# Three tables of 12500 rows picked by one-hot matmuls instead of gathered, and other chunks in the top layer

## The chip, the cores and the metric

The kernel runs on one core of one Trainium2 chip. A core has five engines that matter here: TensorE (PE, matmuls), VectorE (DVE), ScalarE (ACT), GpSimd (POOL, which issues the gathers) and SyncE (SP, which issues most other transfers). Each engine takes its instructions in the order in which they are written, and they hand work to each other by semaphores. The metric is the time of one execution on the device, in microseconds.

## The reference

A recommender's tower. 512 samples have 50 ids each; id f picks a row of 16 numbers from table f. 10 tables have 1000 rows, 13 have 1250, 13 have 12500 and 14 have 125000. All pairs of the 50 rows are multiplied (a gram matrix per sample, 1225 products), and a top of three layers follows:

```
e = jnp.stack([tbl_0[ids[:, 0]], ..., tbl_49[ids[:, 49]]], axis=1)      # 512 x 50 x 16
z = gram(e)[:, i < j]                                                   # 512 x 1225
h = jnp.concatenate([z, dense_ctx], axis=1)                             # 512 x 1241
h = jnp.maximum(h @ W_top1 + b_top1, 0.0)                               # 1241 x 512
h = jnp.maximum(h @ W_top2 + b_top2, 0.0)                               # 512 x 256
y = h @ W_top3                                                          # 256 x 1
```

All of it is float32, and the kernel keeps that precision: a plain fp32 matmul, or an operand split in a rounded part ("hi") and the rest ("lo") that are multiplied apart as fp32r.

## The kernel before, in words

**Rows come in two ways.** The 23 smallest tables (1000 and 1250 rows) are *picked*: the table lies in SBUF as 128 partitions x 8 rows x 16 numbers, the id is divided by 8 (`qh`), the quotient is compared with the partition's number (a one-hot of 128 x 512, line 649 on VectorE, lines 510 and 515 on ScalarE for every third table), two matmuls with the hi and the lo part of the table (line 326) bring the 8 candidate rows into PSUM, VectorE masks the one that the id's remainder names (line 624), and a matmul adds up the mask of six tables at a time (`add_up`, line 340), which ScalarE places in `xt` (lines 524, 527). Tables of 1250 rows reach over 1024, so they have two more matmuls with a second one-hot (`onehot_b`, line 644). Four one-hot buffers (`NOH`) go round.

The other 27 tables are *gathered*: GpSimd issues 108 indirect transfers (line 274), each of which brings 128 rows of 16 numbers to one column group of `emb`. Eight of them make a block of 128 table rows by 8 samples; there are 13 blocks and a half one. Semaphore `gathered[j]` counts block j.

**Steps.** The 512 samples go in 16 steps of 32. Step k takes the gathered rows of its samples out of one or two blocks by a transposing matmul (`turn_step`, line 355), ScalarE copies them into `xt` (line 550), VectorE and ScalarE spread `xt` into a block-diagonal `bd` (lines 665 and 558, double-buffered), TensorE multiplies (`multiply`, lines 452 to 463) into one of two PSUM halves, and ScalarE and VectorE copy the products to `z` (lines 597, 741). For the steps in `EARLY` the turn and the spread of step k + 1 stand ahead of step k's multiply; for the others they stand at the step's beginning.

**The top layer** goes by chunks of steps (`CHUNKS`): 2, 4, 4, 4, 1 and 1 steps. `top1` (lines 384 to 398) has 13 row blocks of w1. For a chunk of 128 samples a block is a plain fp32 matmul; a chunk of 64 or 32 samples has two or four blocks side by side in the array. The chunks in `SPLIT` (2 and 3) take z and w1 split: three fp32r matmuls a block, for which ScalarE makes `z_hi` and `w1_hi` (lines 576, 534) and VectorE `z_lo` and `w1_lo` (lines 721, 631). Then h1 is copied out, turned by four transposes (`turn`, line 407), put through relu (line 689), and multiplied by w2 (`top2`, line 421) and w3 (lines 700 to 705).

**What sets the order.** The lists `middle` and `after` of each engine, written by hand, say which pieces of the top layer stand before and behind each step's multiply. SyncE's queue is in program order too: ids, the broadcast ids, the small tables, and then w1, which lies over the small tables in SBUF and so waits until their last lo part is made (`lo_ready`).

## Time and profile before

| | |
|---|---|
| runs | 170.06, 170.87, 171.35 us, median 170.87 |
| the profiled execution | 170.61 us, span 168.8 us |
| TensorE | 126.8 us busy (75%) |
| VectorE | 81.8 us (48%) |
| ScalarE | 54.7 us (32%) |
| GpSimd | 109.0 us (65%) |
| mean granted clock of TensorE | 0.909 |

The span is what the profiler saw between the first and the last instruction; the device time of the same execution is 1.8 us longer. Shares of busy time are means over three different stretches: the picking (to 41 us), the steps (from 46 us), and what is left when the last rows are there. The granted clock is TensorE's: 1.0 is 2.4 GHz, 0.5 is 1.2 GHz; a value between them is a mean over a stretch that had both.

### The profile page before, as it was taken

Reading aid. Unit: us, or ns where it says so; the run is one execution under the profiler, and the core shown is the slowest. Engines: PE = TensorE matmul, PEld = TensorE weight load, DVE = VectorE, ACT = ScalarE, POOL = GpSimd, SP = SyncE. Lnnn points to the kernel's source line nnn. Section 1 sums busy time; section 2 is a strip of 40 time slices with the busy share of each in tenths; the row PEclk is TensorE's granted clock in tenths of the full one; section 3 lists DMA queues with packets and bytes.
Section 4 is the critical chain, followed back from the end, with each engine's and each line's share of the span. In section 5 each row is a group of like instructions: output and inputs, shape, how many; then the busy total and the mean of one; then the engine's idle time right before and its main releaser. Section 6 shows DMA issues by size and latency. Waiting matters only on the chain.

```text
span 168.8 us, 3770 instructions
## 1 busy us (share of the span) xinstructions
PE 126.8 (75%) x1556; PEld 88.3 (52%) x1556; DVE 81.8 (48%) x203; ACT 54.7 (32%) x121; POOL 109.0 (65%) x112
## 2 busy tenths in 40 slices
PE   0018699998579092694999919578799698999994
PEld 0015337656366060644566715367698488996452
DVE  2048999897474050437607503491261541416233
ACT  3226545522643040433606007530150340304110
POOL 2787877777777777777777777777777777200000
PEclk9999759999999958589699996969999969999999
DMA  6499979940000000000010000000000000000000
GB/s 136 125 343 363 398 223 440 395 107 8 6 13 12 6 8 6 10 12 6 6 12 4 10 8 6 6 6 11 6 12 8 6 10 7 4 4 0 4 0 0
DMA packets 7186, 11.59 MB, mean 69 GB/s; under 512 B 2465, under 2 KB 5121, under 8 KB 6914
## 3 DMA queue, kind: packets, MB, share of 16 engines
q1 hardware_dynamic: 3282, 9.59, 15.6%
q0 software_dynamic: 3456, 0.89, 5.2%
q10 hardware_dynamic: 432, 0.87, 1.8%
q8 instruction: 12, 0.20, 0.5%
q14 instruction: 4, 0.03, 0.1%
HBM read 11.32 MB, written 0.03 MB: 67 GB/s over the span
## 4 chain that ended last, share of the span: by engine, by line
POOL 57%; issue 18%; PE 17%; DVE 3%; DMA 3%; ACT 1%; DVEq 0%; ACTq 0%
POOL emb L274 57%; PE h1p L396 3%; PE h1p L397 2%; PE h1p L398 2%; PE h1p L388 2%; PE gram L388 2%; PE gram L452 2%; DMA emb<-in_table,rows 1%; DMA ids<-in_idx 1%; DVE z_lo L721 1%; PE gram L421 1%; PE h1tp L407 1%; DVE bd L665 1%; PE h2p L421 1%; PE tr L355 1%
## 5 line engine op out<-in xcount | busy, mean ns | idle before, releaser
L274 POOL DMA_INDIRECT emb<-in_table,rows x108 | 108.8, 1007 | 35.7 <-issue 32.6
L665 DVE TENSOR_SCALAR bd<-xt,const 128x200 f32<-128x200 f32 x88 | 23.3, 331 | 34.2 <-ACT xt L550 31.9
L355 PE MATMUL tr<-const,emb 128*128 128x108 f32 x56 | 12.5, 316 | 19.8 <-DMA emb<-in_table,rows 19.3
L388 PE MATMUL h1p<-w,z 128*128 128x512 f32 (+2 forms) x74 | 26.8, 711 | 0.0
L326 PE MATMUL gram<-onehot,hi 128*128 128x512 f32 x23 | 12.1, 524 | 14.2 <-DVE onehot L649 13.1
L355 PEld LDWEIGHTS tr<-const,emb 128*128 128x128 f32 x56 | 9.3, 203 | 25.5 <-DMA emb<-in_table,rows 21.0
L550 ACT COPY xt<-tr 128x108 f32<-128x108 f32 x16 | 4.0, 251 | 55.3 <-PE tr L355 50.3
L452 PE MATMUL gram<-bd,xt 128*32 128x80 f32 x512 | 18.4, 253 | 2.3 <-DVE bd L665 2.3
L624 DVE SCALAR_TENSOR_TENSOR masked<-z,const,gram 128x512 f32<-128x512 uint8 x23 | 16.8, 739 | 2.7 <-PE gram L326 2.7
L452 PEld LDWEIGHTS gram<-bd,xt 128*32 128x32 f32 x512 | 13.2, 118 | 7.3 <-DVE bd L665 3.6
L558 ACT ACTIVATE bd<-xt,const 128x200 f32<-128x200 f32 x40 | 15.9, 453 | 1.4
L457 PE MATMUL gram<-bd,xt 128*32 128x24 f32 (+1 forms) x512 | 16.2, 195 | 0.0
L326 PEld LDWEIGHTS gram<-onehot,hi 128*128 128x128 f32 x23 | 5.2, 228 | 20.4 <-issue 14.5
L457 PEld LDWEIGHTS gram<-bd,xt 128*32 128x32 f32 x512 | 15.8, 120 | 0.0
L388 PEld LDWEIGHTS h1p<-w,z 128*128 128x128 f32 (+2 forms) x74 | 11.7, 236 | 7.1 <-issue 5.7
L741 DVE COPY z<-gram 128x208 f32<-128x208 f32 x16 | 5.9, 369 | 18.2 <-PE gram L463 18.1
L396 PE MATMUL h1p<-w_hi,z_lo 128*128 128x512 f32 x26 | 13.2, 508 | 0.7 <-DVE z_lo L721 0.7
L397 PE MATMUL h1p<-w_lo,z_hi 128*128 128x512 f32 x26 | 11.3, 435 | 0.0
L398 PE MATMUL h1p<-w_hi,z_hi 128*128 128x512 f32 x26 | 11.2, 432 | 0.0
L597 ACT COPY z<-gram 128x208 f32<-128x208 f32 x16 | 5.2, 327 | 16.6 <-PE gram L463 16.5
L326 PE MATMUL gram<-onehot,lo 128*128 128x512 f32 x23 | 10.5, 456 | 0.0
L396 PEld LDWEIGHTS h1p<-w_hi,z_lo 128*128 128x128 f32 x26 | 9.0, 345 | 1.5 <-issue 1.0
(73 smaller groups left out, 168.8 us busy)
## 6 DMA issues: line engine op xcount, KB each, us to landing
z<-scratch SPq DMA_DIRECT2D x3, 768.0 KB, 6.6
emb<-in_table,rows POOLq DMA_INDIRECT x108, 2.3
w<-in_w SPq DMA_DIRECT2D x1, 1536.0 KB, 10.1
w<-in_w SPq DMA_DIRECT2D x1, 1280.0 KB, 6.9
w<-in_w SPq DMA_DIRECT2D x2, 512.0 KB, 3.9
w<-in_tabs SPq DMA_DIRECT2D x1, 896.0 KB, 6.7
w<-in_tabs SPq DMA_DIRECT2D x1, 832.0 KB, 8.2
z<-scratch SPq DMA_DIRECT2D x1, 640.0 KB, 10.7
```

The lines of the kernel that those rows point to most:

```text
L274: pool.indirect_dma_start(out=emb[:, k, o * DIM:(o + 1) * DIM], out_offset=None, in_=table[:, :], in_offset=bass.IndirectOffsetOnAxis(ap=r ...
L326: mm = nc.tensor.matmul(pick[:, g % 4, :], part[:, at, :], moving, start=i == 0, stop=i == len(terms) - 1)
L355: mm = nc.tensor.matmul(tr[:, 0:STEP_ROWS], emb[:, j, :], chosen, start=j == parts[0][0], stop=j == parts[-1][0])
L388: mm = nc.tensor.matmul(h1_of[c][n * w:n * (w + 1), :], z[:, at:at + n, k], w1[:, k, :], start=k < ways, stop=k + ways >= K1 - spare)
L396: nc.tensor.matmul(h1p[:, :], z_lo[:, :, k], w1_hi[:, k, :], start=k == 0, stop=False)
L397: nc.tensor.matmul(h1p[:, :], z_hi[:, :, k], w1_lo[:, k, :], start=False, stop=False)
L398: mm = nc.tensor.matmul(h1p[:, :], z_hi[:, :, k], w1_hi[:, k, :], start=False, stop=k == K1 - 1)
L452: nc.tensor.matmul(pairs_at(k, b, QUAD * t)[:, :, 0:SET], xt[:, k, b, SET * t:SET * t + QUAD], moving[:, :, SET * t:SET * (t + 1)], start= ...
L457: nc.tensor.matmul(pairs_at(k, b, QUAD * q)[:, :, SET:SET + n], xt[:, k, b, SET * t:SET * t + QUAD], moving[:, :, SET * t + c:SET * t + c ...
L558: cp = nc.scalar.mul(bd[:, k % NBD, o, :, :], xt[:, k, :, 0:FIELDS], const[:, C_MASK + o:C_MASK + o + 1])
L624: nc.vector.scalar_tensor_tensor(out=masked[:, g % NMK, :], in0=qh[:, 1, g, :], scalar=const[:, C_H:C_H + 1], in1=pick[:, g % 4, :], op0=A ...
L665: cp = nc.vector.tensor_scalar(bd[:, k % NBD, o, :, :], xt[:, k, :, 0:FIELDS], const[:, C_MASK + o:C_MASK + o + 1], None, ALU.mult)
```

## The change

Three of the 13 tables with 12500 rows are picked instead of gathered, so 24 tables are gathered and 26 picked. 24 x 64 rows are exactly 12 blocks: 96 gathers instead of 108, and no half block. A table of 12500 rows is 12 chunks of 1024 rows and a remainder of 212. A chunk is one one-hot (the id's quotient against the partition's number plus 128 times the chunk) and two matmuls that add to the same PSUM bank; the remainder goes the way of the second part of the tables with 1250 rows. The quotient doesn't fit in 8 bits, so these ids are kept as 16-bit numbers, written to and broadcast from a scratch of their own. One chunk in four has its one-hot from ScalarE. Seven one-hot buffers instead of four go round.

The tables are loaded raw over w1's place (the first behind the small tables, the others over them), cast and subtracted four chunks at a time between the one-hots, and w1's load waits for the last of these subtractions.

In the top layer the chunks are 4, 4, 4, 2, 1 and 1 steps; the first, of 128 samples, is plain, the second and third are split. All the lists `middle` and `after` are new, and `EARLY` is steps 1 to 10.

```diff
-GATHERED = 27
+GATHERED = 24
+MIDS, MID = 3, 12500
+SMALL = SHORTS + LONGS
+CHUNKS_OF = 12
+HOTS = SMALL + MIDS * CHUNKS_OF
-ON_ACT = [g for g in range(PICKED) if g%3==2]
+ON_ACT = [n for n in range(HOTS) if (n % 3 == 2 if n < SMALL else (n - SMALL) % 4 == 3)]
-EARLY = [*range(1, 8), 12]
+EARLY = range(1, 11)
-CHUNKS = [range(0, 2), range(2, 6), range(6, 10), range(10, 14), range(14, 15), range(15, 16)]
+CHUNKS = [range(0, 4), range(4, 8), range(8, 12), range(12, 14), range(14, 15), range(15, 16)]
-SPLIT = [2, 3]
+SPLIT = [1, 2]
-        NOH, NMK = 4, 2 * PER
+        NOH, NMK = 7, 2 * PER
...
+            sp.wait_ge(qm_ready, 2)
+            sp.dma_start(scratch_m.rearrange("(p x) -> p x", p=P), qm16[:, :]).then_inc(qm_written, 16)
...
+            sp.dma_start(raw_mid(0), mids_in[:, 0, :, :]).then_inc(mids_here[0], 16)
...
             sp.wait_ge(lo_ready, 3)
+            for m in range(1, MIDS):
+                sp.dma_start(raw_mid(m), mids_in[:, m, :, :]).then_inc(mids_here[m], 16)
+            sp.wait_ge(mid_lo_ready, 3 * MIDS)
             for i, part in enumerate(PIECES):
...
+            def pick_mid(m):
+                g = SMALL + m
+                pe.wait_ge(masked_ready, g - 3)
+                for c in range(CHUNKS_OF):
+                    n = SMALL + m * CHUNKS_OF + c
+                    hot_here(n)
+                    if c % 4 == 0:
+                        pe.wait_ge(mid_lo_ready, 3 * m + c // 4 + 1)
+                    nc.tensor.matmul(pick[:, g % 4, :], mid_hi[m][:, c, :], onehot[:, n % NOH, :],
+                                     start=c == 0, stop=False)
+                    nc.tensor.matmul(pick[:, g % 4, :], mid_lo[m][:, c, :], onehot[:, n % NOH, :],
+                                     start=False, stop=False).then_inc(chunk_used, 1)
+                extra(g).then_inc(picked, 1)
...
+            middle = {7: [(turn, 0)], 11: [(turn, 1)], 13: [(top1, 2, 12)], 14: [(top1, 3, 10)]}
+            after = {3: [(top1, 0, 0, 2)], 4: [(top1, 0, 2, 6)], 5: [(top1, 0, 6, 12)], 6: [(top1, 0, 12)],
+                     7: [(top2, 0)], 8: [(top1, 1, 0, 6)], 9: [(turn_y, 0), (top1, 1, 6, 12)], 10: [(top1, 1, 12)],
+                     11: [(top2, 1), (top1, 2, 0, 4)], 12: [(turn_y, 1), (top1, 2, 4, 12)],
+                     13: [(turn, 2), (top1, 3, 0, 6), (top2, 2), (top1, 3, 6, 10)],
+                     14: [(turn_y, 2), (turn, 3), (top1, 4), (start_with_bias,), (top2, 3), (turn, 4)],
+                     15: [(top1, 5), (turn_y, 3), (turn, 5), (top2, 4), (turn_y, 4)]}
...
+            for n in range(SMALL, HOTS):
+                m, c = divmod(n - SMALL, CHUNKS_OF)
+                if n in ON_DVE:
+                    one_hot(n)
+                if m == 0 and c in (2, 5):
+                    mask(SMALL - 2 + (c == 5))
+                elif m and c == 2:
+                    mask(SMALL + m - 1)
+                if c % 4 == 3 and m + 1 < MIDS:
+                    rest_of_mid(m + 1, c // 4)
```

VectorE at the end of the picking. Line 649 is a one-hot, 644 the second one-hot of the tables with 1250 rows, 624 a mask, 665 the spread of steps 0 and 1. Before:

```order
L644 TENSOR_SCALAR onehot_b<-qb,const 32x512
L649 TENSOR_SCALAR onehot<-z,const 128x512
L624 SCALAR_TENSOR_TENSOR masked<-z,const,gram 128x512 x3
L665 TENSOR_SCALAR bd<-xt,const 128x200 x11
L741 COPY z<-gram 128x208
```

The same place now (lines 743, 753 and 725 answer to 649, 644 and 624; line 760 is the subtraction of four chunks; the rows go from table 22 to the first table's eighth chunk):

```order
L753 TENSOR_SCALAR onehot_b<-qb_m,const 128x512
L743 TENSOR_SCALAR onehot<-z,const 128x512
L725 SCALAR_TENSOR_TENSOR masked<-z,const,gram 128x512
L760 TENSOR_TENSOR lo<-w,hi 128x512
L743 TENSOR_SCALAR onehot<-qm,const 128x512 x3
L725 SCALAR_TENSOR_TENSOR masked<-z,const,gram 128x512
L760 TENSOR_TENSOR own_lo<-w,own_hi 128x512
L743 TENSOR_SCALAR onehot<-qm,const 128x512 x2
L725 SCALAR_TENSOR_TENSOR masked<-z,const,gram 128x512
L743 TENSOR_SCALAR onehot<-qm,const 128x512
L760 TENSOR_TENSOR own_lo<-w,own_hi 128x512
```

Between the last small table and the spread there are now 27 one-hots, 6 subtractions and the masks.

VectorE around steps 6 and 7 (lines 797, 873, 732, 821 and 853 are the spread, z's copy, w1's difference, the relu of h1 and z's difference). Before, where chunk 2 is split behind step 9:

```order
L741 COPY z<-gram 128x208
L721 TENSOR_TENSOR z_lo<-z,z_hi 128x416
L721 TENSOR_TENSOR z_lo<-z,z_hi 128x624 x2
L631 TENSOR_TENSOR w_lo<-w,w_hi 128x512 x3
L665 TENSOR_SCALAR bd<-xt,const 128x200 x5
```

Now, where chunk 1 is split behind step 7:

```order
L732 TENSOR_TENSOR w_lo<-w,w_hi 128x512 x3
L797 TENSOR_SCALAR bd<-xt,const 128x200 x6
L821 TENSOR_SCALAR h1t<-h1tp 128x512
L873 COPY z<-gram 128x208
L732 TENSOR_TENSOR w_lo<-w,w_hi 128x512 x4
L853 TENSOR_TENSOR z_lo<-z,z_hi 128x416
L853 TENSOR_TENSOR z_lo<-z,z_hi 128x624 x2
```

The differences of w1, which were spread over steps 3 to 9, now stand behind steps 3 to 7, and the relu stands behind three of them and four more stand ahead of z's difference.

TensorE from step 14's second half of the top layer to step 15 (line 471 turns h1, 452 and 448 are `top1`, 485 `top2`, 494 turns y, 424 turns a step). Before, step 15 was turned directly behind chunk 3's last block:

```order
L398 MATMUL h1p<-w_hi,z_hi 128x512
L355 MATMUL tr<-const,emb 128x108
L360 MATMUL tr<-const,emb 64x108
L361 MATMUL tr<-const,emb 64x108
L439 MATMUL gram<-b,ones 64x256
L407 MATMUL h1tp<-const,h 128x128 x4
```

Now:

```order
L471 MATMUL h1tp<-const,h 128x128 x4
L452 MATMUL h1p<-w,z 32x512 x4
L448 MATMUL h1p<-w,z 32x128 x4
L452 MATMUL h1p<-w,z 32x512 x8
...
L485 MATMUL h2p<-w,h1t 64x256 x4
L471 MATMUL h1tp<-const,h 128x128 x4
L424 MATMUL tr<-const,emb 128x96
```

Chunk 4 (step 14 alone), the second layer of chunk 3 and the turn of chunk 4 now stand ahead of step 15.

## Rows read from the trace of the kernel before

**Rows 1.** The page's chain that ended last, shares of the span by engine.

```profile
POOL 57%; issue 18%; PE 17%; DVE 3%; DMA 3%; ACT 1%; DVEq 0%; ACTq 0%
```

**Rows 2.** Timeline of GpSimd: start us, us, engine, line, operation, count, idle before.

```profile
3.50 1.07 POOL L274 DMA_INDIRECT emb<-in_table,rows  x1 [3.06 <-DVE rows L605]
...
128.84 0.94 POOL L274 DMA_INDIRECT emb<-in_table,rows  x1 [0.30 <-issue]
...
143.94 0.94 POOL L274 DMA_INDIRECT emb<-in_table,rows  x1 [0.30 <-issue]
```

**Rows 3.** The chain of waits in order of time: start us, us, what.

```profile
128.84 2.39 DMA emb<-in_table,rows
```

**Rows 4.** Waits of TensorE, 45 to 131 us: total us, times, longest us.

```profile
PE tr L355 <- DMA emb<-in_table,rows: 19.3, 8, 4.5
```

**Rows 5.** Timeline of the picking, 25 to 42 us.

```profile
25.85 0.39 PE L326 MATMUL gram<-onehot,hi 128*128 128x512 f32 x1
26.08 0.39 PE L326 MATMUL gram<-onehot,lo 128*128 128x512 f32 x1
...
27.93 0.48 DVE L649 TENSOR_SCALAR onehot<-z,const 128x512 fp32r<-128x512 uint8 x1
...
28.33 0.74 DVE L624 SCALAR_TENSOR_TENSOR masked<-z,const,gram 128x512 f32<-128x512 uint8 x1
...
32.03 0.74 ACT L510 ACTIVATE apart<-z,const 128x512 f32<-128x512 uint8 x1
...
33.39 0.71 ACT L510 ACTIVATE apart<-z,const 128x512 f32<-128x512 uint8 x1
...
38.56 0.47 DVE L649 TENSOR_SCALAR onehot<-z,const 128x512 fp32r<-128x512 uint8 x1
...
41.10 0.40 PE L326 MATMUL gram<-onehot_b,lo 128*128 128x512 f32 x1
```

**Rows 6.** Timeline, casts and differences of 128x512, two in a row.

```profile
80.35 1.12 ACT L534 CAST w_hi<-w 128x512 fp32r<-128x512 f32 x2
...
81.50 1.34 DVE L631 TENSOR_TENSOR w_lo<-w,w_hi 128x512 fp32r<-128x512 f32 x2
```

**Rows 7.** Timeline, steps 0 to 2: first multiply, the turn behind it, a spread.

```profile
45.97 0.35 PE L452 MATMUL gram<-bd,xt 128*32 128x80 f32 x8 [1.72 <-DVE bd L665]
...
47.04 0.69 PE L355 MATMUL tr<-const,emb 128*128 128x108 f32 x4
...
48.06 1.61 DVE L665 TENSOR_SCALAR bd<-xt,const 128x200 f32<-128x200 f32 x6 [0.31 <-ACT xt L550]
```

**Rows 8.** DMA issues, w1's largest part: count, KB, us from issue to landing.

```profile
w<-in_w SPq DMA_DIRECT2D x1, 1536.0 KB, 10.1
```

**Rows 9.** Timeline of TensorE, pieces of the top layer.

```profile
86.60 1.94 PE L421 MATMUL h2p<-w,h1t 128*64 128x256 f32 x8
...
89.60 2.90 PE L388 MATMUL h1p<-w,z 128*128 128x512 f32 x6
...
139.94 0.62 PE L396 MATMUL h1p<-w_hi,z_lo 128*128 128x512 f32 x1 [0.66 <-DVE z_lo L721]
...
143.20 0.59 PE L355 MATMUL tr<-const,emb 128*128 128x108 f32 x4
...
155.98 1.97 PE L388 MATMUL h1p<-w,z 128*32 128x512 f32 x16
```

**Rows 10.** Timeline, turn of h1, z's difference, last copy of y.

```profile
133.43 0.66 PE L407 MATMUL h1tp<-const,h 128*128 128x128 f32 x4 [0.79 <-DVE h L674]
...
137.72 2.07 DVE L721 TENSOR_TENSOR z_lo<-z,z_hi 128x416 fp32r<-128x416 f32 x3 [0.72 <-ACT z_hi L576]
...
166.86 0.35 DVE L713 COPY emb<-h2p 1x192 f32<-1x192 f32 x1 [0.36 <-PE h2p L430]
```

**Rows 11.** Windows: stretch, length, busy us of each engine, granted clock, DMA share, GB/s.

```profile
111.00:114.00 3.00, 3.00 (x8) 2.63 (x9) 2.97 (x8) 1.42 (x4) 2.09 (x4) 0.50 0.08 6
134.60:136.60 2.00, 1.95 (x69) 1.89 (x69) 0.59 (x1) 0.33 (x1) 1.39 (x3) 0.52 0.07 12
```

More of the change, by code:

```diff
@@ L247, in turned_at @@
             n = samples(*GROUPED[i])
-            at = 256 + (P if i == len(GROUPED) - 1 else 0)
+            at = 256 + (samples(*GROUPED[i - 1]) if i == len(GROUPED) - 1 else 0)
             return h2p[0:1, at:at + n]
@@ L271, in _ @@
             for k in range(BLOCKS):
-                for o in range(GROUPS if k < FULL else GROUPS // 2):
+                for o in range(GROUPS):
                     n = k * GROUPS + o
@@ new lines, in extra @@
+            def extra(g):
+                b = g - SHORTS
+                pe.wait_ge(onehot_b_ready, b // 4 + 1)
+                pe.wait_ge(lo_ready, 3)
+                nc.tensor.matmul(pick[:, g % 4, :], hi[:, SMALL + b, :], onehot_b[:, b // 4 % 2, :], start=False, stop=False)
+                return nc.tensor.matmul(pick[:, g % 4, :], lo[:, SMALL + b, :], onehot_b[:, b // 4 % 2, :],
+                                        start=False, stop=True)
+            def pick_rows(g):
+                hot_here(g)
+                pe.wait_ge(lo_ready, 1 if g < 9 else 2)
@@ L325, in pick_rows @@
-                for i, (part, at, moving) in enumerate(terms):
-                    mm = nc.tensor.matmul(pick[:, g % 4, :], part[:, at, :], moving,
-                                          start=i == 0, stop=i == len(terms) - 1)
-                mm.then_inc(picked, 1)
+                    mm = extra(g)
+                mm.then_inc(picked, 1)
+            def pick_mid(m):
[11 more added lines that the diff above has]
+                extra(g).then_inc(picked, 1)
@@ L467, in _ @@
             for g in range(PICKED):
-                pick_rows(g)
+                if g < SMALL:
+                    pick_rows(g)
+                else:
+                    pick_mid(g - SMALL)
                 if g % PER == 1 and g > PER:
@@ L632, in split_w1, with one_hot @@
                                             ALU.subtract).then_inc(w1_lo_ready, 1)
-            for g in range(PICKED):
+            def one_hot(n):
+                if n >= SMALL + NOH:
+                    dve.wait_ge(chunk_used, n - SMALL - NOH + 1)
+                elif n >= NOH:
+                    dve.wait_ge(picked, n - NOH + 1)
+                m, c = divmod(n - SMALL, CHUNKS_OF)
+                ids_of, own = (qh[:, 0, n, :], C_Q) if n < SMALL else (qm[:, m, :], C_QM + c)
+                nc.vector.tensor_scalar(onehot[:, n % NOH, :], ids_of, const[:, own:own + 1], None,
+                                        ALU.is_equal).then_inc(onehot_dve, 1)
@@ new lines, in one_hot_b, with rest_of_mid @@
+            def one_hot_b(b):
+                if b >= 2:
+                    dve.wait_ge(picked, SHORTS + 4 * (b - 1))
+                if b == 0:
+                    dve.wait_ge(qb_here, 64)
+                ids_of, own = (qb[:, b, :], C_QB) if b < QB else (qb_m[:, :], C_QB + 1)
+                nc.vector.tensor_scalar(onehot_b[:, b % 2, :], ids_of, const[:, own:own + 1], None,
+                                        ALU.is_equal).then_inc(onehot_b_ready, 1)
+            def rest_of_mid(m, q):
+                dve.wait_ge(mid_hi_ready, 3 * m + q + 1)
+                part = slice(4 * q, 4 * q + 4)
+                nc.vector.tensor_tensor(mid_lo[m][:, part, :], raw_mid(m)[:, part, :],
+                                        mid_hi[m][:, part, :].bitcast(fp32), ALU.subtract).then_inc(mid_lo_ready, 1)
@@ L753 @@
     order = field_order(sizes)
-    assert [sizes[f] for f in order[:PICKED]] == [SHORT] * SHORTS + [LONG] * LONGS
+    assert [sizes[f] for f in order[:PICKED]] == [SHORT] * SHORTS + [LONG] * LONGS + [MID] * MIDS
     ids = np.asarray(inputs["ids"])
@@ L761, in by_gather @@
     def by_gather(rows):
[L762 to L764 removed]
+        return rows.reshape(BLOCKS, P, GROUPS).transpose(1, 0, 2).reshape(P, -1)
     idx = np.ascontiguousarray(np.stack([by_gather(mine), by_gather(begin)], axis=1)).astype(np.int32)
     picked_ids = np.ascontiguousarray(
[L769 removed]
+        ids.reshape(LOCALS, GROUPS, FIELDS)[..., order[:PICKED]].transpose(2, 1, 0))
+    mid_ids = np.ascontiguousarray(picked_ids[SMALL - 1:].reshape(P, -1))
+    picked_ids = np.ascontiguousarray(picked_ids[:SMALL].reshape(P, -1))
     tabs = np.zeros((P, TABS, LOW * DIM), np.float32)
+    mids = np.zeros((P, MIDS, CHUNKS_OF, LOW * DIM), np.float32)
     for g, f in enumerate(order[:PICKED]):
[L772 removed]
+        wide = np.zeros(((CHUNKS_OF + 1) * P * LOW, DIM), np.float32)
         wide[:sizes[f]] = tables[f]
[L774 to L775 removed]
+        wide = wide.reshape(CHUNKS_OF + 1, P, LOW * DIM)
+        last = 1
+        if g < SMALL:
+            tabs[:, g] = wide[0]
+        else:
+            mids[:, g - SMALL] = wide[:CHUNKS_OF].transpose(1, 0, 2)
+            last = CHUNKS_OF
         if g >= SHORTS:
             b = g - SHORTS
[L778 removed]
+            tabs[QUAD * (b % 4):QUAD * (b % 4 + 1), SMALL + b] = wide[last, :QUAD]
     dense = np.asarray(inputs["dense_ctx"])
@@ L787 @@
         "picked_ids": picked_ids,
+        "mid_ids": mid_ids,
         "tabs": tabs,
+        "mids": mids,
         "const": constants(),
```

255 lines of the change are left out of this document (146 added, 109 removed).

## Prediction

> **What bounds the kernel now.** I read the chain of waits first: GpSimd's gathers hold 57% of it and "issue", most of it the pause between two gathers, 18% [rows 1]. The gathers in order of time show one stream: from 3.50 to 143.94 us, 0.94 us each and one every 1.25 us (twelve from 128.84 to 143.94), while the last block but the thirteenth's four, block 11, is complete 2.39 us after its last gather began at 128.84, at 131.2 [rows 2, 3]. TensorE waits 19.3 us for gathered blocks between 45 and 131 us [rows 4]. So up to 131 the gathers set the pace; behind them TensorE has 37.6 us left, and there it is mostly TensorE's own work that ends the kernel.
>
> **What the change removes.** Twelve gathers of 1.25 us: 15.0 us of GpSimd. The work now ends with block 11, at 131.2, as above. The loads that are added can slow gathers in the first 65 us (the first one took 1.07 instead of 0.94 [rows 2]); I allow 2 us and put block 11 at 133. If nothing else stood in the way, the last two steps and the top layer behind them would follow at once (rival B).
>
> **What it adds to the picking.** 36 chunks of 1024 rows, each two matmuls on TensorE, 0.23 us from one to the next [rows 5], so 12 x 0.46 + 0.46 for the remainder = 6.0 us a table. VectorE makes 27 of the one-hots: 0.40 us from a one-hot to the instruction behind it, and 0.66 for a mask (0.74 less the 0.08 by which neighbours overlap) [rows 5]; ScalarE makes 9, 1.36 us from one to the next [rows 5]. The split of the three tables is 9 casts on ScalarE (0.56 each) and 9 subtractions on VectorE (0.64: a pair in 1.34 less the overlap) [rows 6]. Three of these subtractions come before the first chunk.
>
> One price is in no row: a one-hot from 16-bit ids. The nearest row is the same instruction from 8-bit ids, 0.40; the upper end is the mask's 0.66, an instruction of the same 512 columns with a second tensor; downwards it could gain no more than 1 us a table, because TensorE's 6.0 us stands there. I take 0.40 and keep the other end as rival C.
>
> The one-hot of table 22 begins at 38.56 today [rows 5]. With the subtractions ahead of it, 1.4 us of them not covered by VectorE's short waits for TensorE, it begins at 40.0, and VectorE comes to the first chunk at 41.7 (0.40 + 0.66 + 0.64). Table one takes it 3 x (1.20 + 0.64) + 2 x 0.66 = 6.8, table two 6.2, so 54.7; ScalarE with 3 x (1.36 + 0.56) = 5.8 a table is beside it. In table three no subtraction is left and TensorE is the slower: 54.8 + 6.0 = 60.8 us, against 41.3 for the last pick now [rows 5]. From there to step 0's multiply it takes 4.67 us now (41.3 to 45.97 [rows 5, 7]); with a last batch of two tables instead of five I take 4.5. **Step 0 starts at 65.3 instead of 45.97.** The added loads, 2.4 MB of tables and the ids, must land before 38 us; the queue issues them from about 13 us on. w1's load is issued after the last subtraction of table two, 54.7, and takes about 10.1 us plus 1.3 to issue [rows 8]: 66, while the top layer first asks for it at 73. Both cost nothing; should either be late, each us shifts the end by one.
>
> **TensorE's work behind step 0**, at full clock: 16 multiplies x 1.07 (45.97 to 47.04 [rows 7]) = 17.1; 15 turns of blocks x 0.3 = 4.5; chunk 0 of the top layer, now 128 samples in plain fp32, 13 x 0.93 (six matmuls are three blocks, 2.90 less the tail [rows 9]) = 12.1; chunks 1 and 2, split, 26 x 0.81 (12 matmuls from 139.94 to 143.20 are four blocks [rows 9]) = 21.1; chunk 3, 64 samples with two blocks side by side, 6.2; chunks 4 and 5, four side by side, 3.15 each (eight blocks in 1.97 [rows 9]) = 6.3; six turns of h1 x 0.6 [rows 10] = 3.5; the second layer 5 x 1.87 [rows 9] = 9.4; y and bias 1.9. Together **82.1 us**. It is the same set as now: the other chunks only change places.
>
> **Its waits.** Nothing waits for gathers: step 10's block is the nearest (block 8, there at about 101, turned at 104). What is late next are the other engines. Steps 0 to 3: VectorE spreads for 1.6 [rows 7] and copies for about 0.4, 2.0 a step against TensorE's 1.4: 2.7 in all. Step 7: relu of chunk 0 stands behind three w1 differences and a spread, 2.1; step 8: top1 of chunk 1 behind four more of them and z's split, 1.7 (the split is 2.07 [rows 10]). Step 11: spread 1.0, z's split of chunk 2 1.35. Step 12: transpose, copy, spread with nothing between, 1.65. Step 13 0.8, step 14 0.6 + 0.9 (z copied, h1 copied, then turned). Step 15 is only begun after chunk 4's turn, relu and spread, 2.3 + 0.4. After chunk 5: 2.1 of hand-overs and 1.95 from the last copy to the end of the span [rows 10]. Together 19.5; and for some eight results that TensorE hands on, whose pipeline runs out 0.1 to 0.2 us behind the next start, 1.3.
>
> So span = 65.3 + 82.1 + 20.8 = 168.2 at full clock. TensorE comes to step 14 at about 143: ten us after block 11 is there. The 15 us are given back in picking and in catching up.
>
> **The clock.** TensorE ran at half clock (1.2 GHz) from 111 to 114 and again from 134.6 to 136.6 [rows 11], where it had just waited only 0.79 us [rows 10] and, a us later, half a us; multiply 13 took 1.9 instead of 1.07 and the work behind it a like amount more. A stretch costs about 1.6 us where TensorE is the bound. Steps 7 and 8 (2.1 and 1.7 of waiting) and 11 to 12 look like that place. I count two: 3.2. Span 171.4. The profiled execution has 1.8 us around its span (170.61 for 168.8) and lies 0.26 under the median of 170.87: **173.4 us**, 1.5% slower.
>
> The Trainium skill, "TensorE: Matmul & The Clock Gate", section "Why this matters for your kernels", ties the loss of full clock to idle gaps between bursts of matmuls and advises dense work. By that rule this schedule, which has only short gaps, keeps 2.4 GHz and gives rival A. The trace agrees only in part: the half clock at 134.6 came after short gaps.
>
> **The rivals.** A measurement of this kernel tells about 1% from no change, that is 169.2 to 172.6.
> - A, not slower: the full clock holds behind step 0, since TensorE has work nearly all the time. Price: the two stretches fall away, 173.4 - 3.2 = 170.2. For it: from 140 to the end the clock is full with waits up to 1 us between. Against it: the half clock at 134.6 [rows 11]. It decides by whether the granted clock falls between steps 7 and 13.
> - B, clearly faster: TensorE catches up by 133 and the gathers bound again. From step 14's turn to the end my sum needs 25.7: 133 + 25.7 + 2.1 = 160.8, or 159 if the gathers aren't slowed. It needs ten us less of waits or work than I count, and I find no row for them.
> - C, much slower: the 16-bit one-hot costs 0.66. Then VectorE bounds all three tables: 9.2 + 8.5 + 6.6 from 41.7, so 66.4 for the last pick instead of 60.8: 179.0. It decides from about 0.45 us a one-hot upwards.
> - D: half clock in four stretches, or picking that interlocks (seven one-hot buffers, three engines at 6 us a table each) and begins step 0 near 68.5: 176.6.
>
> **Chances.** My forecast 0.45 (171.5 to 175.5), A 0.20 (168.6 to 171.8), B 0.06, C 0.10, D 0.19. Range 168.5 to 178.5: it leaves out B, half of C and a little of the rest. Faster by over 1% takes B, a third of A and what there may be in my waits that overlap: 0.18. Within 1%: most of A and a third of my forecast, 0.30. Slower: 0.52.
>
> **What would show it.** Block 11's last gather ends near 130, and TensorE then isn't idle. The last pick ends at 61 and step 0's multiply starts at 65; one-hots from 16-bit ids average under 0.55 us. TensorE's waits for gathered blocks fall from 19.3 to under 3 us. Step 14's turn starts near 143 to 146. The granted clock is half twice behind 65 us. I am wrong if TensorE waits for block 10 or 11, if the last pick is over before 58 or after 64, or if TensorE's time between 65 us and the end is not near 82 of work and 21 of waits.

## The result, and the profile after

The changed kernel takes **173.5 us** (median; 170.8 for the kernel before in the same comparison), a ratio of 1.016 with a 95% interval of 1.011 to 1.021. The profiled execution took 173.31 us, span 171.5 against 168.8. Forecast were 173.4 us and a span of 171.4. Executions of one kernel can fall in a slower state, as one of the changed kernel's four did (178.1 us at a mean granted clock of 0.952 against 0.980); ratios and spans here are those of undisturbed ones.

The granted clock before, in 40 slices of the span:

```profile
PEclk9999759999999958589699996969999969999999
```

Three parts of the page after: the granted clock and the DMA share in 40 slices, and the chain of waits as shares of the span.

```profile
PEclk9999879999999999999999999999999999999699
DMA  5699999600000898000000001000010000000000
...
PE 53%; DVE 25%; DMA 8%; ACT 6%; issue 4%; SPq 2%; DVEq 0%; ACTq 0%
```

GpSimd, 57% of the chain before [rows 1], has left it. TensorE and VectorE hold it now, and the clock has one dip behind the picking, the 6 near the end, where before it had six (from slice 15 on), of which [rows 11] show the last two. TensorE's longest waits from the first multiply to the end (total, times, longest):

```profile
PE gram L516 <- DVE bd L797: 8.1, 8, 2.2
PE h1p L460 <- DVE z_lo L853: 2.9, 2, 1.6
PE h1tp L471 <- ACT h L660: 1.9, 3, 0.9
PE h2p L485 <- DVE h1t L821: 1.1, 1, 1.1
```

The 19.3 us for gathered blocks [rows 4] are gone, and nothing is waited for but results of VectorE and ScalarE, above all the spread (bd). The places where the forecast put numbers, from the timelines of GpSimd and TensorE:

```profile
62.12 0.39 PE L370 MATMUL gram<-onehot_b,lo 128*128 128x512 f32 x1
...
66.79 0.35 PE L516 MATMUL gram<-bd,xt 128*32 128x80 f32 x8 [1.28 <-DVE bd L797]
...
101.42 0.94 POOL L304 DMA_INDIRECT emb<-in_table,rows  x1 [0.30 <-issue]
...
104.84 0.58 PE L424 MATMUL tr<-const,emb 128*128 128x96 f32 x4
...
131.58 0.94 POOL L304 DMA_INDIRECT emb<-in_table,rows  x1 [0.30 <-issue]
...
144.49 0.69 PE L424 MATMUL tr<-const,emb 128*128 128x96 f32 x4
```

The last pick is at 62.12, step 0's first multiply at 66.79. Block 8's last gather begins at 101.42 and block 11's at 131.58; with 2.4 us from issue to landing they are complete at 103.8 and 134.0. Block 8 is turned at 104.84 (step 10), block 11 at 144.49 (step 14). From 66.79 to the end at 171.5 there are 104.7 us.

So the total came out. But two things in it were never told apart: what the picking of three tables does, and what the other chunks and lists do. The experiments start there.

### The profile page after: what moved, and what is told of

It reads as the page before. It is cut to its first block, busy times and chain, and to the rows that moved or that the text cites. A ratio compares the mean times of both kernels' runs of the same rounds, so it can differ in the third digit from the quotient of the medians.

```text
span 171.5 us, 4040 instructions
## 1 busy us (share of the span) xinstructions
PE 135.3 (79%) x1638; PEld 97.3 (57%) x1638; DVE 100.4 (59%) x248; ACT 69.9 (41%) x147; POOL 100.3 (58%) x100
## 4 chain that ended last, share of the span: by engine, by line
PE 53%; DVE 25%; DMA 8%; ACT 6%; issue 4%; SPq 2%; DVEq 0%; ACTq 0%
PE h1p L452 11%; DVE bd L797 6%; DMA w<-in_tabs 5%; PE h1p L460 5%; PE gram L516 4%; PE gram L394 4%; PE h1p L461 4%; PE h1p L462 4%; PE gram L396 3%; DVE masked L725 3%; DVE onehot L743 3%; PE gram L452 3%; DVE w_lo L732 2%; DVE z_lo L853 2%; PE h2p L485 2%
## 5 line engine op out<-in xcount | busy, mean ns | idle before, releaser
L304 POOL DMA_INDIRECT emb<-in_table,rows x96 | 100.1, 1042 | 32.0 <-issue 28.9
L379 PE MATMUL gram<-onehot,hi 128*128 128x512 f32 x23 | 11.9, 516 | 15.2 <-DVE onehot L743 14.6
L516 PE MATMUL gram<-bd,xt 128*32 128x80 f32 x512 | 16.5, 237 | 8.1 <-DVE bd L797 8.1
L452 PE MATMUL h1p<-w,z 128*128 128x512 f32 (+2 forms) x74 | 22.0, 618 | 0.9 <-ACT z L691 0.9
L644 ACT COPY xt<-tr 128x96 f32<-128x96 f32 x16 | 3.9, 241 | 45.1 <-PE tr L424 44.1
L725 DVE SCALAR_TENSOR_TENSOR masked<-z,const,gram 128x512 f32<-128x512 uint8 x26 | 19.0, 737 | 4.2 <-PE gram L370 3.2
L516 PEld LDWEIGHTS gram<-bd,xt 128*32 128x32 f32 x512 | 12.3, 112 | 11.2 <-DVE bd L797 10.3
L521 PE MATMUL gram<-bd,xt 128*32 128x24 f32 (+1 forms) x512 | 14.6, 188 | 0.0
L521 PEld LDWEIGHTS gram<-bd,xt 128*32 128x32 f32 x512 | 13.9, 109 | 0.0
L597 ACT ACTIVATE onehot<-apart 128x512 fp32r<-128x512 f32 x16 | 10.1, 632 | 6.0 <-PE gram L396 4.9
L743 DVE TENSOR_SCALAR onehot<-qm,const 128x512 fp32r<-128x512 uint16 x27 | 11.5, 482 | 0.0
L394 PE MATMUL gram<-onehot,hi 128*128 128x512 f32 x24 | 9.8, 407 | 1.0 <-DVE onehot L743 0.5
```

Of the source, the lines that this page charges most:

```text
L304: pool.indirect_dma_start(out=emb[:, k, o * DIM:(o + 1) * DIM], out_offset=None, in_=table[:, :], in_offset=bass.IndirectOffsetOnAxis(ap=r ...
L379: nc.tensor.matmul(pick[:, g % 4, :], hi[:, g, :], onehot[:, g % NOH, :], start=True, stop=False)
L394: nc.tensor.matmul(pick[:, g % 4, :], mid_hi[m][:, c, :], onehot[:, n % NOH, :], start=c == 0, stop=False)
L452: mm = nc.tensor.matmul(h1_of[c][n * w:n * (w + 1), :], z[:, at:at + n, k], w1[:, k, :], start=k < ways, stop=k + ways >= K1 - spare)
L516: nc.tensor.matmul(pairs_at(k, b, QUAD * t)[:, :, 0:SET], xt[:, k, b, SET * t:SET * t + QUAD], moving[:, :, SET * t:SET * (t + 1)], start= ...
L521: nc.tensor.matmul(pairs_at(k, b, QUAD * q)[:, :, SET:SET + n], xt[:, k, b, SET * t:SET * t + QUAD], moving[:, :, SET * t + c:SET * t + c ...
```

## Experiment 1: the two parts of the change apart

The diff on the changed kernel for old_order_3 (three tables picked, everything of the top layer as before); order_only is its mirror image on the kernel before:

```diff
-EARLY = range(1, 11)
+EARLY = [*range(1, 8), 12]
...
-CHUNKS = [range(0, 4), range(4, 8), range(8, 12), range(12, 14), range(14, 15), range(15, 16)]
-SPLIT = [1, 2]
+CHUNKS = [range(0, 2), range(2, 6), range(6, 10), range(10, 14), range(14, 15), range(15, 16)]
+SPLIT = [2, 3]
...
-            middle = {7: [(turn, 0)], 11: [(turn, 1)], 13: [(top1, 2, 12)], 14: [(top1, 3, 10)]}
+            middle = {8: [(top1, 1, 4, 7)], 9: [(top1, 1, 10, 12)], 10: [(top1, 2, 0, 3)], 11: [(top1, 2, 5, 8)],
...
```

Expected of old_order_3: 

> Three tables picked as in the change, but the top layer's chunks, SPLIT, EARLY and all lists are those of before. Theory P (picking moves step 0 from 46 to 66.8 us, and behind it the NEW lists leave TensorE 21 us of waits, mostly between its pieces): with the old lists the work is the same 82 us, step 0 again starts at 66.8, but the old lists put matmuls between a turn, a spread and a multiply, and their last stretch (from step 14's turn to the end) took 25.6 us with 2.5 us of waits ahead of the end; I expect 10 to 14 us of waits in all, so a span of 160 to 164 and a time of 162 to 166 us. Rival W (the two orders are worth the same, it is TensorE's work and the picking that bound): 173 us, within 1.5. Rival G (gathers bind again as soon as TensorE is quicker): no less than block 11's 133 plus 25.6, a span of 158.6 and a time of 160.4.

Expected of order_only: 

> The kernel before (27 tables gathered, 23 picked) with the new chunks, SPLIT, EARLY and lists alone. Theory P: gathers bind; step 14 now needs block 12, which lands at 141.2 us, and from step 14's turn to the end the new order takes 25.5 at full clock to 27 as measured: a span of 166.7 to 168.2, a time of 168.5 to 170.0 us (0 to 1.4% below before). Rival O (the new lists are slower by themselves, by the waits that they leave): 172 us or more. Rival W: 170.8 us, as before.

Measured: old_order_3 **166.0 us**, ratio to before 0.976 [0.970, 0.983], span 163.1. It is faster than both kernels, at the upper end of what theory P expected, and rival W falls. order_only 182.5 us, ratio 1.069 [1.060, 1.079], span 181.1: here theory P missed by 12 us and rival O holds.

The two parts have opposite signs. Picking three tables instead of gathering them is a gain of 5.7 us of span (168.8 to 163.1); the new chunks and lists cost 8.4 us on top of it (163.1 to 171.5). These are spans of single profiled executions, and that of old_order_3 was the fastest of its four; by the ratios to before (0.976 and 1.016) the gain is 4 us and the cost about 7. Where the 8.4 us lie is told by TensorE's busy time from the first multiply to the end (columns: stretch, length, then busy us and count of TensorE, weight loads, VectorE, ScalarE, GpSimd, granted clock, DMA share, GB/s), first of the changed kernel, then of old_order_3:

```profile
66.79:171.50 104.71, 86.08 (x1402) 66.29 (x1402) 49.04 (x149) 34.00 (x88) 50.19 (x52) 0.98 0.06 9
```

```profile
66.85:163.10 96.25, 86.85 (x1402) 65.82 (x1402) 49.08 (x147) 34.97 (x90) 52.44 (x53) 0.98 0.07 10
```

It is the same 1402 matmuls, the same clock and the same work within 0.8 us. TensorE is idle for 18.6 us in the one and 9.4 in the other. Waits of old_order_3 show what went:

```profile
PE gram L516 <- DVE bd L798: 2.9, 5, 1.3
PE h1p L460 <- DVE z_lo L854: 2.4, 2, 1.6
...
PE tr L424 <- DMA emb<-in_table,rows: 0.7, 1, 0.7
```

The wait for the spread falls from 8.1 to 2.9 us, which is 5.2 of the 9.2; the rest are shorter waits for h1's copy and relu, for z and for z's difference. The old lists put a few blocks of top1 between the turn of a step and its multiply ("middle"), so TensorE has work while ScalarE copies and VectorE spreads. In the new ones that place is mostly empty. (Chunks, `EARLY` and lists were exchanged together, so that this is what fills the waits is read from the traces and was not tested by itself.) The clearest case is step 15 of the changed kernel, where TensorE has nothing between its turn and its multiply:

```profile
155.50 0.36 PE L424 MATMUL tr<-const,emb 128*128 128x96 f32 x2
...
158.08 0.35 PE L516 MATMUL gram<-bd,xt 128*32 128x80 f32 x8 [2.22 <-DVE bd L797]
```

## Experiment 2: two tables picked, 25 gathered

Each order with MIDS = 2 and GATHERED = 25 (100 rows a step, twelve and a half blocks, 100 gathers):

```diff
-GATHERED = 24
+GATHERED = 25
...
-MIDS, MID = 3, 12500
+MIDS, MID = 2, 12500
```

Expected of new_order_2: 

> As the change, but two of the tables with 12500 rows are picked instead of three (25 gathered, 100 gathers, 12 blocks and a half). Theory P: each picked table is 6.0 us of TensorE at the end of picking, so step 0 at 60.8; from there to step 14's turn 77.7 as in the change, so 138.5, after block 11 (133); then 25.5 to 27: a span of 164 to 165.5, a time of 166 to 167.5 us. Rival G (step 14 waited for something other than TensorE, so that an earlier step 0 doesn't move it): 173 us.

Expected of old_order_2: 

> Two tables picked and the old chunks and lists. Theory P: step 0 at 60.8, TensorE would reach step 14 at about 128, so the gathers bind again: block 11 at 132 to 133 plus 25.6: a span of 157.5 to 160, a time of 159.5 to 162 us. Rival W (order is worth nothing): 167 us, as with the new lists.

Measured: new_order_2 174.4 us, ratio 1.026 [1.019, 1.033], span 171.9; old_order_2 173.0 us, ratio 1.018 [1.011, 1.024], span 170.0. My theory missed both, by 7 and by 11 us. I had taken the end to be when TensorE is through with its own work from an earlier start. TensorE did start some six us earlier, and then stood still (TensorE's timeline, new_order_2, then old_order_2):

```profile
92.13 0.75 PE L429 MATMUL tr<-const,emb 128*128 128x100 f32 x2 [5.17 <-DMA emb<-in_table,rows]
```

```profile
122.66 0.75 PE L429 MATMUL tr<-const,emb 128*128 128x100 f32 x2 [4.85 <-DMA emb<-in_table,rows]
```

Step 8 of the one waits 5.17 us for block 7, step 12 of the other 4.85 us for block 10. With three tables picked, 80.4 us stand behind the same step in the new order (changed kernel, step 8's turn at 91.08) and 45.9 us in the old (old_order_3, step 12's turn at 117.23). 92.13 + 80.4 = 172.5, measured 171.9; 122.66 + 45.9 = 168.5, measured 170.0 at a lower mean clock (0.93 against 0.98 over the whole span).

From this comes a law, called T below, to be tested rather than believed: **the end is the latest, over all steps, of (the landing of the last block that this step's turn needs) + (what the lists leave behind that turn).** By it the changed kernel has 66.7 us behind step 10's turn and only 1.0 us of slack there (103.8 against 104.84), not the ten us that the prediction found at step 14.

## Experiment 3: later gathers, at two places

Eight spare gathers, 10 us of GpSimd, into a tile that nobody reads; delay_front has them ahead of block 0, delay_late ahead of block 9, and delay_old ahead of block 0 in the old order:

```diff
             for k in range(BLOCKS):
+                for o in range(GROUPS if k == 0 else 0):
+                    pool.indirect_dma_start(
+                        out=spare[:, o, :], out_offset=None, in_=table[:, :],
+                        in_offset=bass.IndirectOffsetOnAxis(ap=rows[:, o:o + 1], axis=0)).then_inc(spared, 16)
```

Expected of delay_front: 

> The changed kernel with eight spare gathers (into a tile that nobody reads) ahead of block 0, so every block lands 10.0 us later: block 8 at 113.8, block 11 at 144.0. Theory T (what counts is step 10's turn: it needs block 8, there 1.0 us before it is turned, and 66.7 us stand behind it): span 113.8 + 0.1 + 66.7 = 180.6, time 182.5. Rival S (the prediction's ten us at step 14: 134.0 against 144.5, nothing else close): span 171.5 to 172.5, time 173.5 to 174.5.

Expected of delay_late: 

> The changed kernel with the eight spare gathers between block 8 and block 9, so that block 8 lands at 103.8 as before and blocks 9 to 11 at 123.8, 134.0 and 144.0, against turns at 123.9 (step 12), 133.5 (step 13) and 144.5 (step 14). T: only step 13 is late, by 0.5: time 173.5 to 174.5. Rival S says the same. Rival V (the gathers cost more than their place in the queue, since they and VectorE's passes slow each other): over 175.

Expected of delay_old: 

> The changed kernel with the old lists and chunks and with eight spare gathers ahead of block 0 (all blocks 10.0 us later). Law T, applied blind to the other order: with 163.1 us of span its step 10 is turned at 106.16 right when block 8 lands (106.1) and has 56.9 us behind it; step 12 at 117.2 (block 9 at 116.3) has 45.9. Ten us later: 116.1 + 56.9 = 173.0 and 126.3 + 45.9 = 172.2, so span 173.0, time 175. If only the last blocks counted (block 11 at 146.4 against step 14's turn at 137.7, 25.4 us behind it): 171.8. Rival R (half of a delay is absorbed by VectorE and ScalarE having their work done): under 169.

Measured: delay_front **182.8 us**, span 180.6; delay_late 174.8 us, span 172.2; delay_old 174.3 us, span 172.0. T expected spans of 180.6, 172.0 (171.5 and step 13's 0.5) and 173.0. The same ten us of queue time cost 9.1 us in the one place and 0.7 in the other (by medians 9.3 and 1.3). TensorE's timeline of delay_front shows the step that decides, step 10's second block:

```profile
114.55 0.46 PE L430 MATMUL tr<-const,emb 128*128 128x96 f32 x2 [1.01 <-DMA emb<-in_table,rows]
```

114.55 + 66.7 = 181.3 against a span of 180.6. The wait at the step itself is only 1.01 us; steps 6, 8 and 9 had been waiting before it (5.2 us at step 9), so the length of a wait doesn't tell how much a late block costs. In delay_old step 10's block was turned at 115.38, with 56.9 us behind that step in old_order_3: 172.3, measured 172.0. Rival S (ten us of slack) falls by delay_front. delay_old speaks for neither side: T said 173.0 before the run, and the reading that only the last blocks count said 171.8.

## Experiment 4: no gather can be late

Six of eight gathers of each block, in both orders; the kernel leaves out a quarter of the gathered rows, and zeros stand in their place:

```diff
+TAKEN = 6
...
+            nc.gpsimd.memset(emb[:, :, TAKEN * DIM:P], 0.0).then_inc(blank, 1)
...
-                for o in range(GROUPS):
+                for o in range(TAKEN):
...
-                    pe.wait_ge(gathered[j], 16 * GROUPS)
+                    pe.wait_ge(gathered[j], 16 * TAKEN)
```

Expected of light_new: 

> The changed kernel with six of the eight gathers of every block; the last 32 columns of each block are set to zero once, so a quarter of the gathered rows is left out. Block 8 lands near 79 and no block can be late. T (behind 66 us TensorE and its hand-overs alone set the end): the 1.0 us of slack is not binding, span 170.5 to 171.5, time 172.5 to 173.5. Rival B of the prediction (the gathers still hold several us): span under 165.

Expected of light_old: 

> The same relief (six of eight gathers of every block, a quarter of the gathered rows left out) on the changed kernel with the old lists and chunks (163.1 us of span, 166.0 median). T: only the two short waits for blocks 8 and 9 go, 0.7 and up to 0.3: span 162.0 to 162.6, time 164.5 to 165.5. Rival G (gathers still bound there): span under 158. Against light_new it measures what the order of the top layer costs when no gather can be late: T says 8 to 9 us.

Measured: light_new 173.7 us, span 171.9; light_old 165.4 us, span 163.7. T expected spans of 170.5 to 171.5 and 162.0 to 162.6. Neither gains anything over its full relative (171.5 and 163.1); both began step 0 some 0.8 us later, at 67.52 and 67.68. From the first multiply to the end:

```profile
67.52:171.90 104.38, 86.04 (x1402) 66.61 (x1402) 49.58 (x149) 34.10 (x88) 26.62 (x28) 0.98 0.05 7
```

```profile
67.68:163.70 96.02, 87.08 (x1402) 66.22 (x1402) 48.58 (x147) 34.77 (x90) 27.78 (x27) 0.98 0.06 8
```

104.4 and 96.0 us against 104.7 and 96.3 with all gathers. So with three tables picked the gathers bind in neither order, and the order alone costs 8.4 us (8.3 by the medians of these two). That is the cleanest answer to where the twelve removed gathers went: before, with 27 gathered tables, the landing of block 11 at 131.2 and the work behind step 13's turn set the end, with block 10 hardly less late (see the section on the prediction); now it is TensorE with its waits, and the new lists have 9 us more of these. Rival B of the prediction (TensorE catches up and the gathers bind again) is closed by this too: with nothing to bind, the end did not come earlier.

## Experiment 5: the turn a multiply ahead

order_only, the new lists on 27 gathered tables, had come out at 181.1, where T gives 110.38 + 66.7 = 177.1. The diff for order_plain on it:

```diff
-EARLY = range(1, 11)
+EARLY = [*range(1, 8), 12]
```

Expected of order_plain: 

> The kernel before with the new chunks and lists but with its own choice of which steps are turned a multiply ahead, so step 10 is turned behind multiply 9 again (order_only: ahead of it; span 181.1). T: block 9 lands at 110.5 either way, 66.7 us stand behind step 10's turn with one stretch of half clock, and two more such stretches as in order_only make 70: span 179 to 181, time 181 to 183, so the early turn is not the cause of order_only's miss. Rival E (the early turn holds multiply 9 and all that it releases behind block 9): span 175 to 177.5.

Measured: 178.3 us, ratio 1.045 [1.041, 1.048], span 176.5. The span is the one that rival E gives, and T's 179 to 181 missed. TensorE's waits for gathered blocks, in order_only and then in order_plain:

```profile
PE tr L355 <- DMA emb<-in_table,rows: 20.2, 7, 6.4
```

```profile
PE tr L355 <- DMA emb<-in_table,rows: 12.1, 4, 6.5
```

But the chain that ended last (start, us, what) doesn't bear rival E's mechanism out, again order_only and then order_plain:

```profile
118.07 3.38 DMA emb<-in_table,rows
121.49 0.49 PE tr L355 x2
```

```profile
117.10 2.32 DMA emb<-in_table,rows
119.47 0.78 PE tr L355 x2
```

In both it goes through the last gather of block 10 and the second half of step 11's turn. (With 27 gathered tables step 11 needs blocks 9 and 10, with 24 block 8 alone.) Block 9 and step 10's turn, which were to be the cause, aren't on it: behind that turn order_only still waits 0.96 us for block 10. So the 177.1 was T taken at the wrong step. The changed kernel has 58.0 us behind step 11's turn (113.51); with these T gives 179.5 for order_only and 177.5 for order_plain, measured 181.1 and 176.5. Counted over all steps, T comes within 1.6 us of all seven spans of experiments 2, 3 and 5, in experiments 2 and 5 only in hindsight.

Of the 4.6 us between the two spans, 2.0 are block 10, which is turned at 121.49 in the one and 119.47 in the other (its last gather began 1.0 us sooner and took 1.1 less to land; why is open), and 2.4 lie between this turn and that of step 13, 21.5 us (to 142.94) against 19.0 (to 138.50). There order_plain turns step 12 a multiply ahead, which `range(1, 11)` does not, and TensorE waits 0.7 us for VectorE instead of 5.0. The edit changed steps 8 to 10 and step 12 together, so this points at step 12 and doesn't prove it. What it costs that a turn ahead holds the multiply behind a block not yet there remains untested by itself; most of the 8.1 us by which the waits for blocks differ lie off the chain.

## Experiment 6: the clock

In the changed kernel the one stretch of half clock (1.2 GHz) stands behind step 15's wait of 2.22 us, and chunk 5's top1 took 4.66 us instead of 3.15 in it. The diff for filled gives TensorE work in that wait:

```diff
+                if k == STEPS - 1:
+                    for _ in range(8):
+                        nc.tensor.matmul(gram[:, STEPS % 2, 0, :], z_hi[:, :, 0], w1_hi[:, 0, :], start=True, stop=True)
                 multiply(k)
```

Expected: 

> The changed kernel with eight more matmuls of 512 columns on TensorE ahead of the last multiply, where it waits 2.2 us for the spread of step 15; their result is overwritten. Theory K (the half clock of 160 to 164 follows that wait): the clock stays at 1.00, chunk 5's top1 takes 3.15 instead of 4.66 us, span 170.0, time 172.0, ratio to the changed kernel 0.991. Rival (the fall has another cause, or the matmuls run into the wait's end): same or up to 0.5 us slower.

Measured: 173.8 us (171.5 to 175.1 over six runs), span 171.9: no gain that can be told. Windows of the changed kernel, of filled (two) and of light_new (columns as above):

```profile
160.00:162.00 2.00, 2.00 (x20) 0.98 (x16) 0.00 (x0) 0.00 (x0) 0.00 (x0) 0.53 0.03 8
```

```profile
128.00:132.00 4.00, 4.00 (x11) 3.39 (x11) 0.56 (x2) 0.00 (x0) 3.08 (x4) 0.57 0.07 6
...
158.00:162.00 4.00, 3.42 (x80) 3.02 (x84) 2.47 (x10) 1.75 (x5) 0.00 (x0) 1.00 0.02 4
```

```profile
158.00:162.00 4.00, 1.24 (x72) 1.16 (x76) 2.49 (x10) 1.74 (x5) 0.00 (x0) 1.00 0.00 0
```

In filled the clock is full behind step 15, but a dip stands at 128 to 132 instead, behind the 1.69 us that TensorE waited for step 12's spread. In light_new, without any filler, the same wait of 2.2 us at step 15 was passed at full clock, and its dip stands between 128 and 132. So theory K falls: that wait alone does not bring the dip. Each profile with 24 gathered tables shows one or two dips behind 66 us, at varying places. Which gap gets it, and whether an execution without any exists (two of the six runs of filled lie 2 us under the others), is open.

## Experiment 7: what slows a gather

The prediction allowed 2 us for the added loads. The changed kernel's gathers average 1042 ns, 944 being the undisturbed value, but not where the loads are. Windows of the changed kernel, and behind them gathers that began in them, from its timeline:

```profile
40.00:60.00 20.00, 18.89 (x79) 14.01 (x78) 19.76 (x42) 13.08 (x23) 16.04 (x14) 1.00 0.24 64
60.00:65.00 5.00, 5.00 (x47) 3.00 (x46) 0.75 (x1) 0.64 (x3) 3.78 (x5) 1.00 1.02 420
```

```profile
52.96 1.55 POOL L304 DMA_INDIRECT emb<-in_table,rows  x1 [0.30 <-issue]
54.82 1.56 POOL L304 DMA_INDIRECT emb<-in_table,rows  x1 [0.30 <-issue]
...
60.97 0.94 POOL L304 DMA_INDIRECT emb<-in_table,rows  x1 [0.30 <-issue]
```

With all DMA engines busy at 420 GB/s (w1's load) and VectorE nearly idle a gather takes 0.94; with the DMA mostly idle and VectorE busy for 19.8 of 20 us it takes up to 1.56. The diff for side_by_side puts two kinds of VectorE work between the last mask and step 0's spread:

```diff
+            for i in range(10):
+                ...
+                nc.vector.tensor_scalar(onehot[:, i % 3, :], qm[:, 0, :], const[:, C_QM:C_QM + 1], None,
+                                        ALU.is_equal).then_inc(spared, 1)
+            for i in range(8):
+                dve.wait_ge(spared, i + 8)
+                nc.vector.tensor_tensor(onehot[:, (i + 10) % 3, :], masked[:, 0, :], masked[:, 1, :], ALU.add).then_inc(spared, 1)
             spread(0)
```

Expected: 

> The changed kernel with ten more one-source one-hots and then eight additions of two tensors (512 columns each, results not read) on VectorE between the last mask and step 0's spread, 63 to about 72 us, where the loads are over but for w1's. Theory I (a gather's descriptors wait while VectorE runs one-source passes of the fast form): gathers that start under the one-hots take 1.2 to 1.6 us, those under the additions 0.94 to 1.0. Rival J (any VectorE work slows them): both alike over 1.1. Rival L (it is w1's load): neither differs from the gathers right behind.

VectorE's and GpSimd's timelines of it:

```profile
65.52 4.08 DVE L866 TENSOR_SCALAR onehot<-qm,const 128x512 fp32r<-128x512 uint16 x10 [2.19 <-ACT xt L607]
...
67.26 1.28 POOL L305 DMA_INDIRECT emb<-in_table,rows  x1 [0.30 <-issue]
...
68.84 1.18 POOL L305 DMA_INDIRECT emb<-in_table,rows  x1 [0.30 <-issue]
69.53 4.89 DVE L870 TENSOR_TENSOR onehot<-masked 128x512 fp32r<-128x512 f32 x8
70.33 6.78 POOL L305 DMA_INDIRECT emb<-in_table,rows  x1 [0.30 <-issue]
74.34 2.65 DVE L798 TENSOR_SCALAR bd<-xt,const 128x200 f32<-128x200 f32 x11
...
77.42 0.95 POOL L305 DMA_INDIRECT emb<-in_table,rows  x1 [0.30 <-issue]
```

One gather under the additions of two tensors took **6.78 us**, until VectorE was idle again at 77.0; the ones under the one-source one-hots took 1.28 and 1.18. My theory I had the two kinds the wrong way round, and rival L (the load) falls. Rival J, that any VectorE work slows them, is right in kind, but the sizes differ by a factor of seventeen (5.8 us lost against 0.3). The last addition ended at 74.4, which is 2.7 us ahead of the gather's end, so the spread that follows without a pause had its part in it, which this run doesn't separate. The changed kernel's long gathers fit. Its timelines of VectorE and GpSimd, three pairs:

```profile
21.43 2.35 DVE L715 TENSOR_TENSOR lo<-w,hi 128x2048 fp32r<-128x2048 f32 x1 [0.62 <-ACT hi L568]
22.70 1.89 POOL L304 DMA_INDIRECT emb<-in_table,rows  x1 [0.30 <-issue]
...
51.05 0.69 DVE L760 TENSOR_TENSOR lo<-w,hi 128x512 fp32r<-128x512 f32 x1
51.53 1.12 POOL L304 DMA_INDIRECT emb<-in_table,rows  x1 [0.31 <-issue]
...
52.91 0.69 DVE L760 TENSOR_TENSOR lo<-w,hi 128x512 fp32r<-128x512 f32 x1
52.96 1.55 POOL L304 DMA_INDIRECT emb<-in_table,rows  x1 [0.30 <-issue]
```

Each lost about what was left of the subtraction under which it began: 0.95 us of 1.08, 0.18 of 0.21, 0.61 of 0.64.

The Trainium skill, "SBUF — State Buffer", section "Who interferes with whom", says that a VectorE instruction with two SBUF inputs contends with a GpSimd instruction that reads SBUF. A gather reads its row numbers there, and these rows bear the rule out. The same section says of VectorE's two-port modes that whoever issues first holds the shared ports for the whole instruction and the other blocks. The three pairs look like that. The 6.78 us do not fit one instruction: an addition lasts 0.68 us and the gather lost 5.8, so several instructions in a row went ahead of it.

## All runs

The ratio is that to the kernel before as it ran in the same comparison (170.1 to 170.8 us). light_new and light_old leave out a quarter of the gathered rows.

| kernel | median us | ratio to before | span us |
|---|---|---|---|
| changed kernel | 173.5 | 1.016 | 171.5 |
| old_order_3 | 166.0 | 0.976 | 163.1 |
| order_only | 182.5 | 1.069 | 181.1 |
| order_plain | 178.3 | 1.045 | 176.5 |
| new_order_2 | 174.4 | 1.026 | 171.9 |
| old_order_2 | 173.0 | 1.018 | 170.0 |
| delay_front | 182.8 | 1.077 | 180.6 |
| delay_late | 174.8 | 1.029 | 172.2 |
| delay_old | 174.3 | 1.022 | 172.0 |
| light_new | 173.7 | 1.019 | 171.9 |
| light_old | 165.4 | 0.972 | 163.7 |
| filled | 173.8 | 1.011 | 171.9 |
| side_by_side | 184.0 (one run) | | 182.1 |

## The prediction, step by step

The time was right to 0.1 us, and the forecast's side (slower) with it. That it came so near is luck: two of its terms were off by 1.5 and 1.7 us in opposite directions, and its account of what makes the kernel slower was wrong.

In the kernel before the chain that ended last goes from block 11's last gather (128.84 [rows 3]) to the turn of step 13 (start, us, what):

```profile
131.28 0.47 PE tr L355 x2
```

- **What bounds before**: the gathers up to 131. Right, by this row. Block 10 stood hardly behind it: from its wait at step 11, TensorE had no other wait for a block up to step 13's turn at 130.79, and there it lost some 0.3 us more. So no single block was the bound, and the old order with 24 gathered tables gains 5.7 us of span.
- **Block 11 at 133**: 134.0. The allowance of 2 us was a little small (2.7), and for the wrong reason: gathers that lasted over 1 us between 35 and 60 us lost 4.4 us in all (before: 0.9), 3.0 of them the seven that began under a subtraction of two tensors, while w1's load at 420 GB/s cost none anything.
- **The last pick at 60.8**: its last matmul begins at 62.12, in the prediction's measure 62.3 (41.3 stood there for one that begins at 41.10 [rows 5]). The first chunk's one-hot came at 42.30 instead of 41.7. One-hots from 16-bit ids cost 0.40 from one to the next, as taken (three in 1.27, where one lasts 0.48), so rival C's price was not paid. The term mis-sized is table three's start on TensorE: I let it begin with VectorE, at 54.8, but TensorE was still multiplying table two's last chunks and began at 56.45. From 62.3 to step 0's multiply there are the 4.5 us that were taken: 66.79 instead of 65.3.
- **Nothing waits for gathers; step 10 is the nearest**: right, but "ten us after block 11 is there" was read as room, and delay_front shows that there was 1 us. Step 10's margin stood in the prediction as 3 us (101 against 104) and was not followed to the end of the kernel.
- **TensorE's work 82.1 and waits 20.8**: busy 86.1, of which 1.5 are half clock, and idle 18.6; together 103.2 at full clock against 102.9. Work was 2.5 us more than listed (part of it the 1.3 that stand among the waits for pipelines running out), waits about 1 less. Their largest member, the spread, was listed step by step at about the right size.
- **"It is the same set as now: the other chunks only change places"**: true of the work and false as a price. This is the step that failed, and it has no number in the sum, so that the total doesn't show it. The waits were summed for the new lists alone and never for the old, so the loss was laid to picking and to catching up. Picking is a gain of 5.7 us of span; changing places costs 8.4.
- **Two stretches of half clock at steps 7 to 8 and 11 to 12, 3.2 us**: one, at 160 to 164, 1.5 us. Wrong in number and place. Before, the clock had six dips behind the picking, five of them while the gathers set the pace; I had read two. Steps 7 and 8 were passed at full clock with 3.4 us of TensorE idle in 14, and there the advice of the Trainium skill, "TensorE: Matmul & The Clock Gate", section "Why this matters for your kernels" (dense work, no long gaps), came nearer than my reading of one row [rows 11]; at step 15 it did not, as the dip at 160 came behind gaps of 2.2 and 0.6 us. This 1.7 us too much and the 1.5 us that picking was late cancel; with the clock alone right, the forecast would have stood 1.8 us too low.
- **Step 14's turn at 143 to 146, gathers' waits under 3 us**: 144.49, and none.

## What to carry to other kernels

Compare two written orders by TensorE's idle time from one common event to the end, before costing what an order "only moves". The changed kernel had 9.2 us more of waits than the old order leaves, the most of them for the spread, where the old order has a few matmuls between a step's turn and its multiply, and nothing in the work itself showed it.

To judge the slack of a queue, take each consumer in turn: landing of what it needs plus all that is scheduled behind it. The last transfer can have ten us to spare while one in the middle has one. Count every step: where a number of tables changes, other steps need a late block.

Before moving work onto VectorE beside a stream of indirect gathers, count its instructions with two tensor inputs: single ones stretched gathers by what was left of them, and a run of eight with eleven spreads behind it cost one gather 5.8 us.

## What the runs showed of the hardware

- An indirect gather's issue on GpSimd took 0.94 us beside DMA at 420 GB/s and an idle VectorE, 1.2 to 1.3 under a run of one-source one-hots, about 1.55 when it began with a subtraction of two tensors of 0.69 us, and 6.78 under eight additions of two tensors followed by eleven spreads.
- A one-hot of 512 columns costs the same 0.40 us from one to the next from 16-bit as from 8-bit ids.
- TensorE kept its full clock through gaps of 0.9 to 1.7 us at steps 7 to 12, and once through one of 2.2; the dips that did come stood at different places in kernels whose TensorE work around them was the same.
